# A graph kernel's last pass: neighbour rows summed with one-hot matmuls on a split table, and only the leftovers gathered

## The chip, the cores and the metric

The kernel runs on one core of a Trainium2 chip. The metric is the time of one execution on the device in microseconds (us), as the median of several runs. The profile is of one further execution.

## The reference

A graph has 3125 nodes with 128 features each and 103125 directed edges (`src`, `dst`, sorted by `dst`, a self loop for every node). Four graph layers follow one another. Each normalises the features, cuts them at zero, computes something per node from its neighbours and adds it to the features:

- layer 0: attention with eight heads and an embedding per edge type
- layer 1: three graph attention convolutions, one after the other, and a log-softmax
- layer 2: attention with edge features, then a layer norm
- layer 3: a plain normalised sum over the neighbours

Only layer 3 is concerned here:

```python
def _L3_gnn_ref(edge_index, embedding):
    ...
    row = jnp.concatenate([edge_index[0], loop])
    col = jnp.concatenate([edge_index[1], loop])
    deg = jax.ops.segment_sum(jnp.ones_like(row, dtype=embedding.dtype), row, num_segments=N)
    deg_inv_sqrt = jnp.where(deg > 0, jax.lax.rsqrt(jnp.maximum(deg, 1.0)), 0.0)
    norm = deg_inv_sqrt[row] * deg_inv_sqrt[col]
    msgs = norm[:, None] * embedding[row]
    return jax.ops.segment_sum(msgs, col, num_segments=N)
    ...
h = jnp.maximum(_layernorm(x, axis=-1), 0.0)
x = x + _L3_gnn_ref(edge_index, h)
```

## The kernel before

**Blocks, runs, turns.** The nodes are sorted by their number of edges, and 128 of them, one on each partition, make a block; there are `NB` = 25 blocks. A node's edges are cut into runs of 64 slots (`RUN`); `runs_of` reads from a table in SBUF which runs belong to a block. A node with fewer edges has its slots filled up with the number of one spare row, so that every slot of every partition names some row of a table in HBM.

**Six passes.** Each layer or convolution is a pass over all blocks, in a `with nc.Block()` of its own with one instruction stream per engine, and all engines meet between two passes. Each pass reads its neighbours' rows from a table in HBM (`table[0]` to `table[5]`), computes a block, and stores the block's rows to the next table, or to `out` in the last pass, by an indirect DMA that GpSimd issues (`scatter`, L1712).

- Passes 0, 4 and 5 are `edge_pass`: GpSimd fetches every slot by indirect DMAs, one for each slot column, 128 rows at a time (L1884). Eight columns make a chunk. A chunk lands in one of three places `land_a`, `land_b`, `land_c`, each in two halves of four columns; the pairs of a block's chunks go to a and b, the rest to c (`walk`, `walk_numbered`). Before it fills a place again, GpSimd waits until its halves are free (`rows_free_...`).
- Passes 1 to 3 are `conv_pass`, which gets most rows in another way. The table is loaded whole into SBUF, and VectorE splits it into three bfloat16 parts (`split`). For each run, a list has for each of the table's 25 tiles of 128 rows at most one neighbour of each node (`el_loc`); SP loads it, spread to all partitions (800 KB), VectorE turns it into one-hot matrices (`onehots`, L2164), and TensorE multiplies them with the parts (L2352), which fetches the rows. What is left over of a run stands in a second list (`el_ovf`): its first 13 columns (`FIRST`) are gathered by indirect DMAs to `land_a` (L2123), and the rest in turns of 8 (`MORE`) to `land_r` (L2138), as many as the run needs, at least one (`rturn`). SP copies `land_r` to `rows_r` (L2081) before VectorE uses it. VectorE then weighs rows with a softmax, with products over whole tiles (L2204).

**The last pass** is `edge_pass(5, ...)` with `start_l3`, `chunk_l3` and `after_l3`. Its table has rows of 128 floats that already hold the source's norm. For every half chunk, VectorE waits for the landing, sums the four rows with a reduction (L1621), frees the half and adds the sum to `acc` (L1624). After a block, `after_l3` multiplies by the target's norm (L1535), adds to the node's features (L1538), and copies the target rows' numbers (L1349); then GpSimd stores. GpSimd gathers block b before it stores block b - 1. TensorE and ScalarE have no part in this pass.

```python
def chunk_l3(dve, ch, b, x, t):
    for h in BODIES[x]:
        dve.wait_ge(landed(x, h), t * (16 * HALF) + 16 * HALF)
        dve.tensor_reduce(part[:], rows_of(x, h, D)..., AX.X, ALU.add)...
        dve.sem_inc(s(f"rows_free_{x}{h}"), 1)
        dve.tensor_tensor(acc[:], acc[:], part[:], ALU.add)...
```

## Time and profile before

| what | value |
|---|---|
| median of 3 timed runs | 9714.17 us (9713.4 to 9723.11) |
| the profiled execution | 9695.11 us, span 9693.4 us |
| busy: GpSimd (POOL) | 5447.7 us, 56% |
| busy: VectorE (DVE) | 4712.5 us, 49% |
| busy: TensorE (PE) | 2422.0 us, 25% |
| busy: ScalarE (ACT) | 1377.4 us, 14% |
| mean granted TensorE clock | 0.571 of full speed |

Times count from the start of the span. An engine is busy while it runs an instruction; register, branch, semaphore and DMA-issuing instructions of the other engines are not counted, but an indirect DMA on GpSimd (DMA_INDIRECT) is, for as long as GpSimd writes its descriptors; the data lands later. In a line of instructions, L1884 is line 1884 of the kernel file, out<-in are the names in the program, and what stands in brackets or behind the bar is the idle time before, with what ended it ("issue" is nothing that the profile shows, POOLq is GpSimd's own sequencer, which handles waits and registers). The passes end at about 3190 (pass 0), 4330, 5460 (passes 1 and 2), 6670 (pass 3) and 8292 us (pass 4); the last pass is what follows.

### The profile page before, as it was taken

How to read it: one execution, taken by the hardware profiler on the slowest of the kernel's cores; microseconds unless marked ns; L12 is line 12 of the kernel's file. 1: busy time of each engine (PE TensorE's matmuls, PEld its weight loads, DVE VectorE, ACT ScalarE, POOL GpSimd, SP SyncE). 2: the span in 40 equal slices, each digit the busy share in tenths (PEclk: the TensorE clock that was granted, in tenths of full speed). 3: DMA queues.
4: the chain of work that ended last, by engine and by line, in shares of the span. 5: the costliest groups of instructions: out<-in, count | busy, mean ns of one | idle time of the engine just before them, and what ended most of it. 6: DMA issues, size and time to landing. Idle time of an engine off the chain costs nothing. (4 is left out here: it accounts for less than half of the span.)

```text
span 9693.4 us, 86247 instructions
## 1 busy us (share of the span) xinstructions
PE 2422.0 (25%) x13871; PEld 1758.6 (18%) x13872; DVE 4712.5 (49%) x11034; ACT 1377.4 (14%) x3118; POOL 5447.7 (56%) x5485
## 2 busy tenths in 40 slices
PE   4240455555444323322333312221000000000000
PEld 3230133332222223322333211110000000000000
DVE  9477344444444545545455556664454444222222
ACT  0210011111111112221222212221111111000000
POOL 0001345554444567766777677776666555566666
PEclk9999555555555555555555555555555555555555
DMA  0121133333233334454344433444222212222212
GB/s 17 28 48 18 52 77 83 84 82 71 73 72 73 78 85 86 86 76 88 84 86 84 78 76 74 71 68 49 52 51 49 47 45 48 38 46 47 46 45 44
DMA packets 367915, 606.98 MB, mean 63 GB/s; under 512 B 204086, under 2 KB 226275, under 8 KB 367739
## 3 DMA queue, kind: packets, MB, share of 16 engines
q0 software_dynamic: 172320, 399.83, 25.0%
q1 hardware_dynamic: 161098, 166.66, 5.4%
q10 hardware_dynamic: 34449, 40.02, 1.3%
q14 instruction: 38, 0.31, 0.0%
q8 instruction: 10, 0.16, 0.0%
HBM read 528.97 MB, written 25.36 MB: 57 GB/s over the span
## 5 line engine op out<-in xcount | busy, mean ns | idle before, releaser
L2123 POOL DMA_INDIRECT land_a<-table,run_now x1014 | 1453.6, 1434 | 353.5 <-issue 278.1
L1884 POOL DMA_INDIRECT land_b<-table,idx_b x936 | 918.1, 981 | 347.8 <-issue 270.6
L1884 POOL DMA_INDIRECT land_a<-table,idx_a x936 | 915.5, 978 | 348.6 <-issue 265.7
L1884 POOL DMA_INDIRECT land_c<-table,idx_c x912 | 898.1, 985 | 334.3 <-issue 244.9
L2138 POOL DMA_INDIRECT land_r<-table,idx_r x744 | 823.9, 1107 | 271.9 <-issue 223.5
L1322 PE MATMUL bank<-ident,hid 128*128 128x128 f32 x175 | 78.0, 446 | 3124.7 <-PEq L1321 1312.1
L2352 PE MATMUL bank<-tab,oh 128*128 128x136 bf16 x5850 | 620.1, 296 | 497.4 <-PEq L2349 434.0
L1997 PE MATMUL bank<-rel,onehot 64*128 64x128 f32 x1856 | 510.9, 451 | 682.6 <-PEq L1995 479.4
L2352 PEld LDWEIGHTS bank<-tab,oh 128*128 128x128 bf16 x5850 | 580.9, 136 | 551.3 <-issue 548.8
L1997 PEld LDWEIGHTS bank<-rel,onehot 64*128 64x128 f32 x1856 | 450.0, 324 | 1011.2 <-issue 1011.2
L1322 PEld LDWEIGHTS bank<-ident,hid 128*128 128x128 f32 x175 | 31.9, 182 | 3222.0 <-issue 3222.0
L2204 DVE TENSOR_TENSOR prod<-rows,wt 128x4864 f32<-128x4864 f32 x75 | 392.0, 5226 | 451.3 <-DVEq L2203 432.2
L1576 DVE TENSOR_TENSOR kk<-bank,own 128x512 f32<-128x512 f32 x232 | 160.5, 692 | 868.8 <-DVEq L1586 584.6
L2217 DVE TENSOR_TENSOR prod<-prod 128x512 f32<-128x512 f32 (+4 forms) x654 | 539.1, 824 | 16.8
L1712 POOL DMA_INDIRECT table<-stage,stage_i x150 | 150.9, 1006 | 445.7 <-POOLq L1711 395.0
L2283 ACT ACTIVATE rows<-bank 128x408 f32<-128x408 f32 (+1 forms) x702 | 302.4, 489 | 621.4 <-ACTq L2282 614.7
L1561 ACT ACTIVATE sc<-top 128x8 f32<-128x8 f32 x232 | 48.5, 209 | 2128.5 <-ACTq L1560 1673.0
L1580 DVE TENSOR_REDUCE sc<-kk 128x32 f32<-128x512 f32 x464 | 318.5, 686 | 43.9 <-issue 2.3
L1576 DVE TENSOR_TENSOR kk<-work,own 128x512 f32<-128x512 f32 x232 | 160.9, 693 | 365.1 <-DVEq L1597 197.9
L1879 POOL COPY idx_c<-run_now 128x8 int32 x114 | 24.2, 213 | 553.6 <-PEq L2008 373.2
L967 POOL DMA_INDIRECT rec<-rec_id,at_i x26 | 24.7, 948 | 493.9 <-POOLq L966 493.9
L1571 DVE TENSOR_REDUCE work<-prod 128x136 f32<-128x1224 f32 x116 | 274.8, 2369 | 17.0
(400 smaller groups left out, 6486.0 us busy)
## 6 DMA issues: line engine op xcount, KB each, us to landing
loc<-el_loc SPq DMA_DIRECT2D x78, 800.0 KB
rows_r<-land_r SPq DMA_DIRECT2D x93, 544.0 KB
typ<-el_typ SPq DMA_DIRECT2D x232, 128.0 KB
attr<-in_edge_attr ACTq DMA_DIRECT2D x75, 343.8 KB
land_a<-table,run_now POOLq DMA_INDIRECT x1014
land_a<-table,idx_a POOLq DMA_INDIRECT x936
land_b<-table,idx_b POOLq DMA_INDIRECT x936
land_c<-table,idx_c POOLq DMA_INDIRECT x912
```

The costliest lines, as they stand in the source:

```text
L1571: dve.tensor_reduce(work[:, SLOTS, 0:HV], prod[:].rearrange("p s c -> p c s"), AX.X, ALU.add).then_inc(ch.semaphore, ch.one())
L1576: dve.tensor_tensor(kk[h][:], keys, slots(queries, HALF), ALU.mult).then_inc(ch.semaphore, ch.one())
L1580: dve.tensor_reduce(sc[:, h * HALF:(h + 1) * HALF, :], kk[h][:].rearrange("p s (h d) -> p s h d", h=HEADS), AX.X, ALU.add).then_inc(ch.sem ...
L1712: pool.indirect_dma_start(target, bass.IndirectOffsetOnAxis(ap=stage_i[0:rows].bitcast(U32), axis=0), stage[0:rows], None).then_inc(s("tab ...
L1884: pool.indirect_dma_start(rows_of(x, h, width)[:, n, :], None, source, bass.IndirectOffsetOnAxis(ap=idx[x][:, c:c + 1].bitcast(U32), axis= ...
L1997: last = pe.matmul(ps_rel[h][:, c * D:(c + 1) * D], onehot[mine, :, c], rel[mine], start=c == 0, stop=False, skip_group_check=True)
L2123: pool.indirect_dma_start(land_a[:, c, :], None, source, bass.IndirectOffsetOnAxis(ap=run_now[:, c:c + 1].bitcast(U32), axis=0)).then_inc( ...
L2138: pool.indirect_dma_start(land_r[:, c, :], None, source, bass.IndirectOffsetOnAxis(ap=idx_r[:, c:c + 1].bitcast(U32), axis=0)).then_inc(s( ...
L2204: dve.tensor_tensor(prod[:, 0:n].rearrange("p s (h d) -> p s h d", h=HEADS), of[:, :, 0:D].rearrange("p s (h d) -> p s h d", h=HEADS), wt[ ...
L2217: dve.tensor_tensor(prod[:, 0:half], prod[:, 0:half], prod[:, half:2 * half], ALU.add).then_inc(ch.semaphore, ch.one())
L2283: act.activation(rows[:, g * BANKC:g * BANKC + m].rearrange("p s w -> p (s w)"), ps_got[g % PSB][:, 0:m * W1], ACT.Copy).then_inc(s(f"bank ...
L2352: last = pe.matmul(ps_got[g % PSB][:, c * W1:(c + 1) * W1], oh[:, g * BANKC + c], tab[:, g * BANKC + c, x], start=x == 0, stop=x == 2, ski ...
```

## The change

The last pass is no longer an `edge_pass`. A new function `sum_pass` handles it, with the lists of the convolution passes. Here a row needs no weight before it is summed, so TensorE adds the fetched rows up in PSUM: 25 matmuls per run, each of one one-hot tile with the 384 columns of its table tile's three parts, 13 into one bank and 12 into another. VectorE adds both banks' parts to `sum_c`. GpSimd gathers the 13 and the turns of 8 as in the convolution passes; VectorE sums them straight from `land_a` and `land_r`, without the copy by SP. `after_l3` reads `sum_c` instead of `acc`; `start_l3`, `chunk_l3` and the buffers `acc` and `part` of `edge_buffers` go away, and the buffers of pass 4 are given back before the last pass. The core of the diff:

```diff
         def after_l3(dve, ch, b, wait, meanwhile):
-            dve.tensor_scalar(tmp[:], acc[:], dis[:, bass.ds(b, 1)], None, ALU.mult).then_inc(ch.semaphore, ch.one())
+            dve.tensor_scalar(tmp[:], sum_c[:], dis[:, bass.ds(b, 1)], None, ALU.mult).then_inc(ch.semaphore, ch.one())
...
-        def chunk_l3(dve, ch, b, x, t):
-            for h in BODIES[x]:
-                dve.wait_ge(landed(x, h), t * (16 * HALF) + 16 * HALF)
-                dve.tensor_reduce(part[:], rows_of(x, h, D).rearrange("p s c -> p c s"), AX.X, ALU.add).then_inc(ch.semaphore, ch.one())
-                dve.wait_ge(ch.semaphore, ch.count)
-                dve.sem_inc(s(f"rows_free_{x}{h}"), 1)
-                dve.tensor_tensor(acc[:], acc[:], part[:], ALU.add).then_inc(ch.semaphore, ch.one())
...
+        def sum_pass(number, stage, target):
...
+            halves = [range(0, NB // 2 + 1), range(NB // 2 + 1, NB)]
+            sizes = [min(BANKC, NB - g) for g in range(0, NB, BANKC)]
+            loc = sb("loc_l3", [P, PC * P], F16)
+            oh = sb("oh_l3", [P, PC, P], BF16)
+            tab = sb("tab_l3", [P, NB, 3, D], BF16)
+            whole = [sb(f"whole{k}_l3", [P, BANKC, D]) for k in range(2)]
+            rest = sb("rest_l3", [P, BANKC, D])
+            land_a, land_r = sb("land_a_l3", [P, FIRST, D]), sb("land_r_l3", [P, MORE, D])
+            part = sb("part_l3", [P, D])
+            ps_sum = [bank[1 + k][:, 0:3 * D] for k in range(2)]
...
+                    load_list(0)
+                    load_loc(0)
+                    for g, m in enumerate(sizes):
+                        sp.wait_ge(s(f"whole_free{g % 2}"), 1)
+                        sp.sem_inc(s(f"whole_free{g % 2}"), -1)
+                        sp.dma_start(whole[g % 2][:, 0:m], source[g * BANKC * P:(g * BANKC + m) * P].rearrange("(k p) w -> p k w", p=P)).then_inc(s(f"whole_in{g % 2}"), 16)
+                    total = sp.value_load(rbounds[0:1, NB:NB + 1], min_val=2, max_val=RMAX)
+                    with sp.Fori(1, total) as r:
+                        load_list(r)
+                        load_loc(r)
+                    load_loc(total)
...
+                    def gathers(b):
+                        r0, r1 = runs_of(pool, b)
+                        with pool.Fori(r0, r1) as r:
+                            turns = turns_of_overflow(pool, r)
+                            pool.wait_ge(s("list_in"), 16)
+                            pool.sem_inc(s("list_in"), -16)
+                            pool.wait_ge(s("land_a_free"), 1)
+                            pool.sem_inc(s("land_a_free"), -1)
+                            pool.tensor_copy(run_now[:], run_idx[:]).then_inc(ch.semaphore, ch.one())
+                            pool.wait_ge(ch.semaphore, ch.count)
+                            pool.sem_inc(ch.semaphore, -ch.clear())
+                            pool.sem_inc(s("list_free"), 1)
+                            for c in range(FIRST):
+                                pool.indirect_dma_start(land_a[:, c, :], None, source,
+                                                        bass.IndirectOffsetOnAxis(ap=run_now[:, c:c + 1].bitcast(U32), axis=0)).then_inc(s("got_a_l3"), 16)
+                            with pool.Fori(0, turns) as i:
+                                pool.wait_ge(s("land_r_free"), 1)
+                                pool.sem_inc(s("land_r_free"), -1)
+                                pool.tensor_copy(idx_r[:], run_now[:, bass.ds(i * MORE + FIRST, MORE)]).then_inc(ch.semaphore, ch.one())
+                                pool.wait_ge(ch.semaphore, ch.count)
+                                pool.sem_inc(ch.semaphore, -ch.clear())
+                                for c in range(MORE):
+                                    pool.indirect_dma_start(land_r[:, c, :], None, source,
+                                                            bass.IndirectOffsetOnAxis(ap=idx_r[:, c:c + 1].bitcast(U32), axis=0)).then_inc(s("got_r_l3"), 16)
+                    gathers(0)
+                    with pool.Fori(1, NB) as b:
+                        gathers(b)
+                        scatter(pool, stage, target)
+                    scatter(pool, stage, target, TAIL)
...
+                    def onehots():
+                        dve.wait_ge(s("loc_in"), 16)
+                        dve.sem_inc(s("loc_in"), -16)
+                        dve.tensor_scalar(oh[:].rearrange("p c n -> p (c n)"), loc[:], iota_p[:], None, ALU.is_equal).then_inc(ch.semaphore, ch.one())
+                        dve.wait_ge(ch.semaphore, ch.count)
+                        dve.sem_inc(s("oh_ready"), 1)
+                        dve.sem_inc(s("loc_free"), 1)
...
+                    def add_landed(of, free):
+                        dve.tensor_reduce(part[:], of.rearrange("p s c -> p c s"), AX.X, ALU.add).then_inc(ch.semaphore, ch.one())
+                        dve.wait_ge(ch.semaphore, ch.count)
+                        dve.sem_inc(s(free), 1)
+                        dve.tensor_tensor(sum_c[:], sum_c[:], part[:], ALU.add).then_inc(ch.semaphore, ch.one())
+                        dve.wait_ge(ch.semaphore, ch.count)
+                    def chunks(b):
+                        dve.tensor_copy(sum_c[:], blk(own0, b, 0, D)).then_inc(ch.semaphore, ch.one())
+                        dve.wait_ge(ch.semaphore, ch.count)
+                        dve.sem_inc(ch.semaphore, -ch.clear())
+                        r0, r1 = runs_of(dve, b)
+                        with dve.Fori(r0, r1) as r:
+                            turns = turns_of_overflow(dve, r)
+                            t0 = dve.value_load(rstart[0:1, bass.ds(r, 1)], min_val=0, max_val=RMAX * RUN // MORE)
+                            for k in range(2):
+                                dve.wait_ge(s(f"sum_ready{k}"), 1)
+                                dve.sem_inc(s(f"sum_ready{k}"), -1)
+                                for x in reversed(range(3)):
+                                    dve.tensor_tensor(sum_c[:], ps_sum[k][:, x * D:(x + 1) * D], sum_c[:], ALU.add).then_inc(ch.semaphore, ch.one())
+                                    dve.wait_ge(ch.semaphore, ch.count)
+                                dve.sem_inc(s(f"sum_free{k}"), 1)
+                            dve.wait_ge(s("got_a_l3"), r * (16 * FIRST) + 16 * FIRST)
+                            add_landed(land_a[:], "land_a_free")
+                            onehots()
+                            dve.sem_inc(ch.semaphore, -ch.clear())
+                            with dve.Fori(0, turns) as i:
+                                dve.wait_ge(s("got_r_l3"), (t0 + i) * (16 * MORE) + 16 * MORE)
+                                add_landed(land_r[:], "land_r_free")
+                                dve.sem_inc(ch.semaphore, -ch.clear())
+                    for name in ["land_a_free", "land_r_free"]:
+                        dve.sem_inc(s(name), 1)
+                    onehots()
+                    for g, m in enumerate(sizes):
+                        split(g, m)
+                    chunks(0)
+                    def finish(b, stored):
+                        after_l3(dve, ch, b, lambda: dve.wait_ge(s("table_stored"), stored), None)
+                        dve.wait_ge(ch.semaphore, ch.count)
+                        dve.sem_inc(ch.semaphore, -ch.clear())
+                    with dve.Fori(1, NB) as b:
+                        finish(b - 1, 16 * (before_this - 1) + 16 * b)
+                        chunks(b)
+                    finish(NB - 1, 16 * (before_this + NB - 1))
...
+                    def sum_rows(of_pass=False):
+                        pe.wait_ge(s("oh_ready"), 1)
+                        pe.sem_inc(s("oh_ready"), -1)
+                        for k, tiles in enumerate(halves):
+                            pe.wait_ge(s(f"sum_free{k}"), 1)
+                            pe.sem_inc(s(f"sum_free{k}"), -1)
+                            for c in tiles:
+                                if of_pass and c % BANKC == 0:
+                                    pe.wait_ge(s("tab_ready"), 1)
+                                    pe.sem_inc(s("tab_ready"), -1)
+                                last = pe.matmul(ps_sum[k], oh[:, c], tab[:, c].rearrange("p x d -> p (x d)"),
+                                                 start=c == tiles[0], stop=c == tiles[-1])
+                            last.then_inc(s(f"sum_ready{k}"), 1)
+                    total = pe.value_load(rbounds[0:1, NB:NB + 1], min_val=2, max_val=RMAX)
+                    sum_rows(True)
+                    with pe.Fori(1, total):
+                        sum_rows()
...
-        edge_pass(5, D, table[5], start_l3, chunk_l3, after_l3, None, None, None, stage2, out)
+        with ExitStack() as scope:
+            (run_idx, run_now, idx, msk, left2, typ, typ_d, onehot, feat, ft, sc, sh, wt, sw,
+             kk, work, prod, land) = edge_buffers(scope, 4)
+            edge_pass(4, D, table[4], start_l2, chunk_l2, after_l2, act_copy_l2, None,
+                      lambda pe: pe_project(pe, wo2[:], D), stage2, table[5], features=True, copies=True)
+        sum_pass(5, stage2, out)
```

## Rows read from the trace of the kernel before

**Rows 1.** Windows by stage: pass 3 and the last pass (header first).
```profile
core 0: us, PE busy (x) PEld busy (x) DVE busy (x) ACT busy (x) POOL busy (x), PEclk, DMA share, GB/s
5460.00:6670.00 1210.00, 266.80 (x2114) 218.19 (x2113) 729.21 (x1654) 257.33 (x517) 835.30 (x685) 0.55 0.42 71
8292.00:9693.00 1401.00, 0.00 (x0) 0.00 (x0) 328.25 (x564) 0.00 (x0) 940.14 (x1095) 0.50 0.24 45
```

**Rows 2.** Groups of instructions in the last pass: busy us, mean ns | idle before, releasers.
```profile
L1884 POOL DMA_INDIRECT land_a<-table,idx_a x312 | 298.0, 955 | 116.7 <-issue 87.1 <-POOLq L1881 13.6 <-POOLq L1876 8.8
...
L1624 DVE TENSOR_TENSOR acc<-acc,part 128x128 f32<-128x128 f32 x232 | 69.3, 299 | 34.0
L1712 POOL DMA_INDIRECT out<-stage,stage_i x25 | 25.6, 1024 | 13.6 <-issue 7.0 <-POOLq L1711 6.3 <-POOLq L1861 0.3
...
L1879 POOL COPY idx_c<-run_now 128x8 int32 x38 | 7.6, 199 | 42.3 <-DVEq L1623 39.3 <-issue 3.0
```

**Rows 3.** Timeline of GpSimd, ends of the last pass: start us, us, instruction [idle before].
```profile
8301.38 0.24 POOL L1865 COPY run_now<-run_idx 128x66 int32<-128x66 int32 x1 [9.10 <-POOLq L1861]
...
9678.29 0.94 POOL L1884 DMA_INDIRECT land_c<-table,idx_c  x1 [0.30 <-issue]
...
9686.80 1.57 POOL L1712 DMA_INDIRECT out<-stage,stage_i  x1 [6.26 <-POOLq L1711]
```

**Rows 4.** The page's costliest groups over the whole execution.
```profile
L2123 POOL DMA_INDIRECT land_a<-table,run_now x1014 | 1453.6, 1434 | 353.5 <-issue 278.1
...
L2138 POOL DMA_INDIRECT land_r<-table,idx_r x744 | 823.9, 1107 | 271.9 <-issue 223.5
...
L2352 PE MATMUL bank<-tab,oh 128*128 128x136 bf16 x5850 | 620.1, 296 | 497.4 <-PEq L2349 434.0
...
L1571 DVE TENSOR_REDUCE work<-prod 128x136 f32<-128x1224 f32 x116 | 274.8, 2369 | 17.0
```

**Rows 5.** Timeline of one run in pass 3, GpSimd and SP.
```profile
5581.18 0.26 POOL L2118 COPY run_now<-run_idx 128x72 int32<-128x72 int32 x1
...
5598.56 0.21 POOL L2134 COPY idx_r<-run_now 128x8 int32 x1
...
5608.33 0.95 POOL L2138 DMA_INDIRECT land_r<-table,idx_r  x1 [0.30 <-issue]
...
5611.23 0.48 SPq L2081 DMA_DIRECT2D rows_r<-land_r  x1
...
5614.56 0.19 POOL L2134 COPY idx_r<-run_now 128x8 int32 x1 [5.28 <-POOLq L2133]
```

**Rows 6.** Timeline in pass 3: a one-hot and a product beside gathers.
```profile
5548.56 1.05 DVE L2164 TENSOR_SCALAR oh<-loc,iota_p 128x3200 bf16<-128x3200 f16 x1 [0.26 <-DVEq L2163]
5548.92 1.51 POOL L2138 DMA_INDIRECT land_r<-table,idx_r  x1 [0.31 <-issue]
5549.96 5.23 DVE L2204 TENSOR_TENSOR prod<-rows,wt 128x4864 f32<-128x4864 f32 x1 [0.35 <-DVEq L2203]
5550.73 5.27 POOL L2138 DMA_INDIRECT land_r<-table,idx_r  x1 [0.30 <-issue]
```

**Rows 7.** Timeline at the start of pass 3: first list copy, the split's ends.
```profile
5508.82 0.24 POOL L2118 COPY run_now<-run_idx 128x72 int32<-128x72 int32 x1 [12.59 <-POOLq L2117]
...
5512.93 0.58 DVE L2174 CAST tab<-whole 128x408 bf16<-128x408 f32 x1 [0.35 <-DVEq L2171]
...
5542.29 0.23 DVE L2183 CAST tab<-rest 128x136 bf16<-128x136 f32 x1
```

**Rows 8.** Timeline of the last run of pass 3: last gather, transfer of its rows.
```profile
6620.17 0.94 POOL L2138 DMA_INDIRECT land_r<-table,idx_r  x1 [0.30 <-issue]
...
6627.88 0.47 SPq L2081 DMA_DIRECT2D rows_r<-land_r  x1
```

**Rows 9.** Windows late in pass 3: a turn of mostly filling, the last run.
```profile
6568.00:6572.00 4.00, 0.00 (x0) 0.00 (x0) 0.00 (x0) 1.24 (x1) 2.87 (x4) 0.50 1.03 44
...
6584.50:6627.30 42.80, 8.78 (x78) 6.99 (x78) 26.33 (x60) 9.50 (x19) 30.15 (x25) 0.58 0.67 67
```

More of the change, by code:

```diff
@@ L1230, in edge_buffers @@
             landing = {(x, q): bb(f"land_{x}{q}", [P, HALF * W0]) for x, q in PLACES}
-            return lists + masks + types + feats + scores + values + (landing, bb("acc", [P, D]), bb("part", [P, D]))
+            return lists + masks + types + feats + scores + values + (landing,)
         def rows_of(x, q, width):
@@ L2382, in program @@
         (run_idx, run_now, idx, msk, left2, typ, typ_d, onehot, feat, ft, sc, sh, wt, sw,
-         kk, work, prod, land, acc, part) = edge_buffers(of_l0, 0)
+         kk, work, prod, land) = edge_buffers(of_l0, 0)
         edge_pass(0, W0, table[0], start_l0, chunk_l0, after_l0, act_copy_l0, None, pe_to_conv1, stage1, table[1],
```

75 lines of the change are left out of this document (64 added, 11 removed).

## The prediction

> **What bounds the kernel now.** I read the windows by stage first, then the groups of instructions of the last pass, then its timeline. In the last stretch of 1401 us only GpSimd is busy for most of the time, 940.14 us; VectorE has 328.25 us, ScalarE and TensorE nothing, and the 16 DMA engines a share of 0.24 [rows 1]. So GpSimd's issuing sets the pace: 312 gathers like the row shown for land_a, 312 for land_b and 304 for land_c, 928 in all, each near 0.955 us with some 0.3 us before the next [rows 2]. Waiting for VectorE is a small part: the 38 index copies for land_c waited 39.3 us for it in total [rows 2]. In the timeline the pass's work on GpSimd runs from 8301.38 (first list copy) to the end of the last gather at 9678.29 + 0.94 = 9679.23, that is 1377.9 us, then comes a last store at 9686.80 [rows 3]. The span ends at 9693.4. The profiled execution took 9695.1, 19 us (0.2%) below the median 9714.2 of the timed runs; the sum below is made in the profiled execution and its difference is taken off the median.
>
> **What the change removes and puts on GpSimd.** The 928 gathers go, with their index copies. What comes is what the three convolution passes already do with the same lists: per run of a block 13 gathers, and per turn 8. On the page those passes have 1014 and 744 such gathers together [rows 4]. 1014 / 39 = 26 groups of 13 a pass, one of them fetched ahead for nothing (the code of these passes calls the fetch once more after the last block; the new pass does not), so 25 runs; 744 / 24 = 31 turns. New: 25 x 13 + 31 x 8 = 573 gathers for 928.
>
> **What one run costs GpSimd.** The third convolution pass shows a run without much disturbance. From its list copy at 5581.18 to the index copy of its turn at 5598.56 the 13 gathers took 17.4 us; the turn took from there to the end of the last gather, 5608.33 + 0.95 = 5609.28, 10.7 us [rows 5]. A store of a block's result is 1.02 us and 0.3 us of issuing [rows 2], 1.3 us. That makes 29.4 us for a run with one turn. Beside it VectorE builds the next one-hot matrix once a run: the gather that ran then took 1.51 us where its neighbours take 0.95 [rows 5, 6], so 0.6 us more: 30.0 us. From both sides: nothing, if the one-hot falls between gathers, or its whole 1.05 us. By the Trainium skill (SBUF — State Buffer, section "Who interferes with whom") a tensor_scalar of VectorE in a fast two-port mode takes the port pair that it shares with GpSimd for its whole length and the one that comes second blocks fully; this speaks against moving one-hots beside gathers. By that rule the price would be up to 1.05 us a run, 26 us in all where I put 15. The row lies between the two, and I go by the row.
>
> **Turns beyond the first.** 31 - 25 = 6, at 10.7 us each, 64 us. There is one land_r buffer now, filled by GpSimd and summed by VectorE directly, so before each such turn GpSimd waits until the turn before it has landed and is reduced; its next list and its next 13 gathers are queued behind that wait, and nothing else is. Landing: from 5609.28 to 5611.23, when the transfer waiting for it was issued, 1.95 us [rows 5]. The reduction over 8 rows is 1024 elements; 1224 take 2369 ns [rows 4], so 2.0 us. With 0.2 us of restart 4.2 us, for five of the six. In the convolution passes, where a transfer sits in between, this wait was 5.28 us [rows 5], an upper end; the lower is landing alone, 2 us.
>
> **The start.** VectorE splits the table into three bfloat16 parts before anything can be summed. In the third convolution pass the list copy was at 5508.82, the first instruction of the split began at 5512.93, the last ended at 5542.29 + 0.23 = 5542.52, 33.7 us after the copy [rows 7]. Rows are 128 wide here instead of 136, 6% less of 29.6 us: 32 us. Then six additions from PSUM, 0.30 us each like the additions of 128 columns, at most the 0.69 us of 512 columns read from PSUM; a reduction of 13 x 128 = 1664 elements, 3.2 us; its addition; the next one-hot; the reduction of land_r, 2.0 us [rows 2, 4, 6]: with the gaps 10 us. So land_r comes free 42 us after the list copy, while GpSimd has its first turn out after 17.4 + 10.7 = 28.1: a wait of 14 us, once. If VectorE has to wait more, it is this term that grows.
>
> **What lies beside.** TensorE: 5850 matmuls of 136 columns were busy for 620.1 us, 0.106 us each, in stages of which the third had a granted clock of 0.55 [rows 1, 4], near the lower of its two levels. 384 columns are 0.30 us, 25 of them 7.5 us a run. They start as soon as the one-hot is built, in the run before, and have until VectorE's next sums, some 15 us later. If that cover were gone, it is 7.5 us a run, 190 us. VectorE has in a run 1.8 us of PSUM sums, 3.2 + 2.0 us of reductions, 1.05 us of one-hot, about 3 us of copies, products and small additions: 11 us of 30, all after landings, so nothing of it is on the path while land_a is free before GpSimd wants it again. In the last runs the turn lands 6620.17 + 0.95 to 6627.88, 6.8 us late [rows 8], reduction and finish of the block follow until about 13 us into the next run, the sums until 19, land_a arrives at about 22 and is free at 26, 4 us before GpSimd's next run. SP's list and location loads wait for VectorE only, not for GpSimd's stores, and have a whole run.
>
> **The sum.** 25 x 30.0 - 1.3 (one store comes after the last gather) + 64 + 14 + 5 x 4.2 = 848 us for 1377.9 us: 530 us less. The start of the pass has a list of 36 KB for one of 33 KB and one more large load, I take 2 us; at the end 7.6 us lie between the last gather and the last store now [rows 3], and with a landing of 6.8 us [rows 8], a reduction of 2.0 and the block's finish it is near 12: 4 us. 524 us less: 9171 in the profiled execution, 9190 as a median. Its own range: 9140 (no waits for land_r, no stretched gathers, -50) to 9240 (the whole one-hot, and a 1.3 us gap at each run while GpSimd loads its registers, +50).
>
> **Rivals.**
> - The DMA engines become the bound. The lists are filled up with one and the same spare row, and where most of a gather is filling the engines are busy at a share of 1.03 while they move 44 GB/s [rows 9], 1.5 us for 64 KB, more than GpSimd's 1.25. For it: the last run of the third convolution pass had a share of 0.67 over 42.8 us, 28.7 us of 30. Against it: that run had the rows_r copy as well, and a run without much filling has far less (0.42 is the mean of that whole stage, 1210 us [rows 1], 20 us a run). If half of the gathers, 287, were served at 1.6 us where GpSimd issues one each 1.25, that is +100 us, 9290. Chance 0.12.
> - The pace of the convolution passes stays. Lists and gathers are the same; the third pass took 1210 us with its start [rows 1]. From its first list copy [rows 7] to its end it took 1161; then the gain is 1378 - 1161 - 6 = 211 us, 9500. Against it: in that pass gathers of 5.27 us stand beside products of 5.23 us on VectorE [rows 6], and these products have no counterpart here. Chance 0.07.
> - Slower: every landing is waited for. land_a and land_r are single buffers; if VectorE comes to each landing late, because the block's finish and PSUM sums stand ahead of it, GpSimd stops after all 25 + 31 groups. It decides from 530 / 56 = 9.4 us a group. With the late landing of 6.8 us, the reduction of 3.2 and the sums of 1.8, 12 us a group: 848 - 35 + 672 = 1485, with the ends 113 us more than now, 9830. For it: six of these waits exist for certain. Against it: the 13 gathers of the next run stand between two uses of land_r, and a turn between two of land_a. Chance 0.04, 0.01 of which ends near no change.
> - That fewer gathers are saved than counted is shut out by the lists, which are those of the convolution passes, and in the code nothing in their counts depends on the pass. That the pass is faster than its own range (landings hidden, no gaps): 0.04.
>
> **How the numbers follow.** Forecast 0.73, DMA bound 0.12, old pace 0.07, serial landings 0.04, faster still 0.04. The likeliest gives 9190. For 8 in 10 the range takes in the forecast's own range with a little below it and the DMA case: 9130 to 9300. A measurement of this kernel tells 0.2% from no change; all cases but the slow one lie beyond: faster 0.96, within 0.2% 0.01, slower 0.03.
>
> **What would show it.** In the profile after: 573 gathers in the last pass instead of 928 with a mean still near 0.96 us (if it is above 1.1, VectorE's port or the DMA engines hold them); one-turn runs every 30 us between list copies; GpSimd's index copies of a turn waiting for VectorE only six times, once about 14 us; TensorE's sums finished before VectorE asks. If GpSimd's list copies wait for land_a in most runs, the third rival is at work; if the DMA share is near 1 over whole runs, the first.

## The result, and the profile after

The changed kernel takes 9231.1 us (median of 8 runs, 9221.9 to 9247.3) where the kernel before, beside it, takes 9713.8 us (9699.6 to 9723.5): ratio 0.9507, 95% interval 0.9496 to 0.9517. That is 483 us less; the forecast was 524 us less, 9190. The profiled execution took 9237.7 us.

Windows by stage of the changed kernel, the third convolution pass and the last pass (the last pass from the fourth pass's last store to the end of the span; columns as in [rows 1]):

```profile
core 0: us, PE busy (x) PEld busy (x) DVE busy (x) ACT busy (x) POOL busy (x), PEclk, DMA share, GB/s
5475.00:6683.00 1208.00, 271.03 (x2111) 222.97 (x2110) 729.16 (x1654) 257.40 (x517) 833.16 (x682) 0.55 0.42 71
8310.00:9236.00 926.00, 165.23 (x625) 76.97 (x625) 266.49 (x433) 0.00 (x0) 591.82 (x655) 0.58 0.42 68
```

The third convolution pass is what it was [rows 1]. The last pass has 926 us for 1401, and GpSimd's busy time fell from 940 to 592 us; GpSimd is still the busiest by far. TensorE's 625 matmuls are 165 us of it, 6.6 us a run.

Groups of instructions in that last pass (busy us, mean ns of one | idle before, and what ended it), to be set beside [rows 2]:

```profile
L2431 POOL DMA_INDIRECT land_a_l<-table,run_now_l x325 | 309.4, 952 | 122.8 <-issue 108.2 <-POOLq L2428 11.4 <-POOL run_now_l L2426 2.6
L2440 POOL DMA_INDIRECT land_r_l<-table,idx_r_l x248 | 243.4, 981 | 90.5 <-issue 79.8 <-POOLq L2438 7.8 <-POOL idx_r_l L2436 1.6
...
L2426 POOL COPY run_now_l<-run_idx_l 128x72 int32<-128x72 int32 x25 | 6.5, 259 | 44.2 <-POOLq L2425 37.0 <-issue 7.1
L2436 POOL COPY idx_r_l<-run_now_l 128x8 int32 x31 | 6.1, 198 | 43.1 <-POOLq L2435 43.0
...
L2482 DVE TENSOR_REDUCE part_l<-land_a_l 128x128 f32<-128x1664 f32 x25 | 73.5, 2938 | 117.8 <-DMA land_a_l<-table,run_now_l 109.9 <-issue 7.2 <-DVE sum_c L2501 0.7
L2482 DVE TENSOR_REDUCE part_l<-land_r_l 128x128 f32<-128x1024 f32 x31 | 58.2, 1877 | 248.7 <-DMA land_r_l<-table,idx_r_l 219.5 <-issue 25.6 <-DVEq L2507 3.6
```

325 + 248 = 573 gathers stand for 928, at nearly the same length each. Most of what the forecast lacked is in the two rows of copies. Ahead of the list copies (L2426) there are 44.2 us of idle, of which 7.8 lie ahead of the first; the forecast had nothing for the other 36.4. Ahead of the index copies (L2436) there are 43.1 us, where it had 35.

Timeline of GpSimd in the changed kernel: the first list copy, an undisturbed run between two list copies, a late list copy, and the last store (start us, us, instruction [idle before]), beside [rows 3] and [rows 5]:

```profile
8319.42 0.24 POOL L2426 COPY run_now_l<-run_idx_l 128x72 int32<-128x72 int32 x1 [7.76 <-POOLq L2425]
...
8527.80 0.26 POOL L2426 COPY run_now_l<-run_idx_l 128x72 int32<-128x72 int32 x1
...
8557.45 0.26 POOL L2426 COPY run_now_l<-run_idx_l 128x72 int32<-128x72 int32 x1
...
9149.77 0.30 POOL L2426 COPY run_now_l<-run_idx_l 128x72 int32<-128x72 int32 x1 [8.98 <-POOLq L2425]
...
9206.56 0.94 POOL L2440 DMA_INDIRECT land_r_l<-table,idx_r_l  x1 [0.30 <-issue]
...
9224.23 1.57 POOL L1694 DMA_INDIRECT out<-stage,stage_i  x1 [15.42 <-POOLq L1693]
```

From the first list copy to the end of the last gather (9207.50) it is 888.1 us, forecast 848; from there to the end of the span (9236.0) 28.5 us, forecast 18. A run with one turn that nothing disturbs takes 8557.45 - 8527.80 = 29.65 us, forecast 30.0. So the run is right, and the excess is in waits. The list copy at 9149.77 has 8.98 us of idle ahead of it, which the profile puts down to L2425, the wait for land_a. GpSimd's sequencer divides this time (durations in ns, then first and last start):

```profile
L2423 POOLq EVENT_SEMAPHORE  x1: 13/13/13, 9145.2 to 9145.2; - x1
...
L2425 POOLq EVENT_SEMAPHORE  x1: 17/17/17, 9149.6 to 9149.6; - x1
```

It came past the wait for its list (L2423) only at 9145.2, held up till then by its own register steps, and past the wait for land_a at 9149.6. So about half of the 8.98 us, 4.3, was waiting for land_a. VectorE's timeline beside it shows why land_a was late:

```profile
9119.89 0.23 DVE L2490 COPY sum_c<-own_l 128x128 f32 x1 [0.35 <-issue]
9141.81 0.94 DVE L2501 TENSOR_TENSOR sum_c<-bank,sum_c 128x128 f32<-128x128 f32 x3 [21.69 <-issue]
9145.41 0.94 DVE L2501 TENSOR_TENSOR sum_c<-bank,sum_c 128x128 f32<-128x128 f32 x3 [2.66 <-DVEq L2499]
9146.59 2.94 DVE L2482 TENSOR_REDUCE part_l<-land_a_l 128x128 f32<-128x1664 f32 x1 [0.24 <-DVE sum_c L2501]
...
9156.15 0.23 DVE L2490 COPY sum_c<-own_l 128x128 f32 x1 [0.35 <-issue]
9159.56 0.62 DVE L2501 TENSOR_TENSOR sum_c<-bank,sum_c 128x128 f32<-128x128 f32 x2 [3.18 <-DVEq L2499]
```

Between its copy of sum_c and its first bank sum VectorE stood idle for 21.69 us in one run and for 3.18 us in the next, with the same few register instructions between them. The view of line 833 (a load of the block's bounds), for VectorE's sequencer in the first of these two runs and then in the second (durations in ns, min/median/max):

```profile
L833 DVEq FUSED_REGOPS  x2: 700/700/700, 9120.6 to 9123.5; - x2
L833 DVEq TENSOR_LOAD <-rbounds x1: 700/700/700, 9122.1 to 9122.1; - x1
L833 DVEq SEQ_ASSERT  x1: 690/690/690, 9124.9 to 9124.9; - x1
...
L833 DVEq FUSED_REGOPS  x2: 53/122/190, 9156.5 to 9157.0; - x2
L833 DVEq TENSOR_LOAD <-rbounds x1: 312/312/312, 9156.6 to 9156.6; - x1
L833 DVEq SEQ_ASSERT  x1: 23/23/23, 9157.2 to 9157.2; - x1
```

From 9120.6 on each step takes 0.70 us and starts 1.40 us after the one before; an assertion of 0.023 us takes 0.690. Some 16 such steps make the 22 us. I call this a stretch of slow steps. It is not VectorE's alone: in the same stretch GpSimd's register instructions at the top of its loop step in the same beat (its last one ends at 9144.5), and both are free of it at the same time. In the last pass of the changed kernel there are some ten to a dozen such stretches, and the full ones run for about 38 us from the first slow step of any engine to the last. Divided as above, the 36.4 us ahead of the list copies are 8 us of waiting for land_a, in five runs, and some 28 us ahead of that wait, nearly all in runs where GpSimd's own steps are slow.

### The profile page after: what moved, and what is told of

Its sections match the earlier page's. It is cut to its first block and busy times, and to the rows that moved or that the text cites. A ratio compares the mean times of both kernels' runs of the same rounds, so it can differ in the third digit from the quotient of the medians.

```text
span 9236.0 us, 85804 instructions
## 1 busy us (share of the span) xinstructions
PE 2599.5 (28%) x14496; PEld 1847.4 (20%) x14497; DVE 4651.2 (50%) x10903; ACT 1376.7 (15%) x3118; POOL 5094.1 (55%) x5045
## 5 line engine op out<-in xcount | busy, mean ns | idle before, releaser
L1866 POOL DMA_INDIRECT land_b<-table,idx_b x624 | 618.8, 992 | 231.3 <-issue 184.2
L1866 POOL DMA_INDIRECT land_a<-table,idx_a x624 | 616.9, 989 | 231.8 <-issue 178.3
L1866 POOL DMA_INDIRECT land_c<-table,idx_c x608 | 605.4, 996 | 222.5 <-issue 164.5
L2431 POOL DMA_INDIRECT land_a_l<-table,run_now_l x325 | 309.4, 952 | 122.8 <-issue 108.2
L2548 PE MATMUL bank<-tab_l,oh_l 128*128 128x384 bf16 x625 | 165.2, 443 | 713.9 <-PEq L2543 247.2
```

What stands on the lines that cost most here:

```text
L1866: pool.indirect_dma_start(rows_of(x, h, width)[:, n, :], None, source, bass.IndirectOffsetOnAxis(ap=idx[x][:, c:c + 1].bitcast(U32), axis= ...
L2431: pool.indirect_dma_start(land_a[:, c, :], None, source, bass.IndirectOffsetOnAxis(ap=run_now[:, c:c + 1].bitcast(U32), axis=0)).then_inc( ...
L2548: last = pe.matmul(ps_sum[k], oh[:, c], tab[:, c].rearrange("p x d -> p (x d)"), start=c == tiles[0], stop=c == tiles[-1])
```

## The experiments

The runs were made in four groups, each beside the kernel before, which took 9597, 9607, 9674 and 9599 us in them (9714 in the first measurement); so ratios to it are compared. The times inside the last pass are read from each profiled execution, as above; the idle time ahead of copies is GpSimd's before its list and index copies, the first list copy left out.

| kernel | median us | ratio (95%) | passes 1 to 3 | last pass | list copy to last gather | idle ahead of copies in it | behind it |
|---|---|---|---|---|---|---|---|
| changed kernel | 9231.1 | 0.9507 (0.9496 to 0.9517) | 3489 | 925 | 888.1 | 79.5 | 28.5 |
| the same again | 9140.8 | 0.9512 (0.9497 to 0.9528) | 3448 | 944 | 909.0 | 106.6 | 26.7 |
| padding spread | 9068.5 | 0.9451 (0.9436 to 0.9467) | 3404 | 905 | 878.0 | 70.9 | 18.2 |
| few sums | 9112.9 | 0.9495 (0.9479 to 0.9511) | 3439 | 909 | 873.6 | 66.1 | 26.4 |
| first run | 9132.6 | 0.9516 (0.9496 to 0.9535) | 3443 | 931 | 893.2 | 85.1 | 28.6 |
| no one-hot | 9123.1 | 0.9507 (0.9491 to 0.9522) | 3445 | 922 | 886.3 | 86.0 | 27.3 |
| loads moved | 9124.1 | 0.9502 (0.9486 to 0.9518) | 3444 | 925 | 890.4 | 81.8 | 26.4 |
| spread, loads moved | 9035.9 | 0.9399 (0.9383 to 0.9415) | 3414 | 915 | 888.0 | 81.8 | 18.0 |
| two buffers | 9188.2 | 0.9502 (0.9487 to 0.9518) | 3464 | 912 | 878.1 | 67.4 | 25.3 |
| all of these | 9099.7 | 0.9403 (0.9387 to 0.9418) | 3454 | 914 | 877.0 | 63.9 | 27.8 |
| gathers alone | 9172.5 | 0.9483 (0.9464 to 0.9501) | 3459 | 902 | 867.9 | 67.0 | 25.2 |
| blocks written out | 9137.2 | 0.9514 (0.9496 to 0.9533) | 3441 | 942 | 907.4 | 106.9 | 26.0 |

**The changed kernel again.** It is the measure for the rest.

> The changed kernel once more, on the chip of the next three, as their measure: 0.95 of the kernel before; in the trace the last pass some 888 us from first list copy to end of last gather and a tail near 28 us, with VectorE's 22 us stretches of slow register steps in the late runs.

Its ratio is that of the first measurement. Inside, the pass from list copy to last gather came to 909.0 us, 21 more than in the first profile, and its list copies stood right behind a reduction of land_a in eight runs, with 59 us of idle ahead of them (25 of these waiting for land_a), where the first profile has five runs and 29 us (8). So stretches of slow steps fall differently in each execution, and a pass time alone has an uncertainty of some 20 us; below I go by the whole time for gains and by the pass for what waits.

**The padding spread.** The code that makes the lists puts 48 rows in place of one:

```
- memset(fill, (NPAD - 1) * RUN + 1)
+ hi = p >> 3; j = min((p >> 1) - 4 * hi, 2)
+ fill[p, 32:] = (hi * 128 + 125 + j) * RUN + 1
```

> All the padding slots of the overflow lists point at one table row; here they point at 48 padding rows, at most four partitions to a row; nothing else is changed. Theory A (the padding gathers of late runs fill the DMA engines, and while they are full and for some 20 us after, the sequencers of VectorE, GpSimd and SyncE step once in 1.40 us in place of once in 0.1 us; this is what makes land_a late): the 22 us idle stretches of VectorE ahead of its bank sums go, the waits of the list copies for land_a go (29 us after the first), the last pass comes to 845 to 860 us from first list copy to end of last gather (888 in the changed kernel), the tail behind it to some 18 us (28.5), the whole to 9180 or less, with whatever the convolution passes gain beside it. Theory B (TensorE's new burst of 25 matmuls in each run slows the sequencers): padding is no matter, the last pass stays within 10 us of 888 and the tail near 28. Theory C (VectorE's order of work and the single landing buffers, not the DMA engines): no change either, 9231.

```profile
8153.32:9058.20 904.88, 160.62 (x625) 75.41 (x625) 265.92 (x433) 0.00 (x0) 594.48 (x655) 0.58 0.22 70
```

That is the window of its last pass, and the next lines are GpSimd's waits in it (us in total, times, longest) and, from the view of line 834, one kind of VectorE's register steps:

```profile
POOL idx_r_l L2456 <- POOLq L2455: 36.7, 6, 17.9
POOL run_now_l L2446 <- POOLq L2445: 34.2, 6, 7.7
...
L834 DVEq SEQ_ASSERT  x25: 2/23/1380, 8197.4 to 9016.0; - x25
```

The DMA engines' share fell from 0.42 to 0.22 for the same gathers and bytes, so the padding did fill them. Theory A falls nevertheless: the slow steps are still there (an assertion of 1.38 us), and the list copies in five late runs still have 26.5 us of idle ahead of them. The gain is real, 0.6% of the kernel before, some 55 us, but lies mostly elsewhere: 34 to 40 us in the three convolution passes, against the three kernels of the same group whose lists are as before, and in the last pass 7 us in the waits for land_r (the five behind the first 3.7 to 3.8 us each, for 4.2 to 5.7). The tail is 18.2 us, as forecast; in this execution no stretch of slow steps fell on the last run, so that part cannot be given to the padding alone.

The kernel before with the same edit:

> The kernel before with the same 48 padding rows in its overflow lists (which its last pass does not read). The changed kernel gained 54 us by them: some 35 us ahead of the last pass and 20 in it. If the first part is the convolution passes' padding gathers, the kernel before gains 25 to 45 us too, all ahead of its last pass, and its last pass stays within 5 us of itself. If the gain ahead of the last pass was chance or the chip, nothing moves.

Ratio 0.9964 (0.9952 to 0.9977), 36 us less at the medians. Passes 1 to 3 took 3406 us, 38 to 42 less than in the two kernels of the same group with one padding row (the changed kernel, and the one with loads moved; both differ from the kernel before in the last pass only), and the last pass 1399 us, for 1402 in the profile before. So the padding cost the kernel before as much in these passes, and it is not part of what this change did.

**Is it the new work beside the gathers?** First TensorE's burst:

```
- for c in tiles:
+ for c in tiles if of_pass else (tiles[0], tiles[-1]):
```

> After the first run TensorE does only the first and last matmul of each of the two banks, 4 in place of 25; the other tiles' first neighbours are left out of the sum. Theory A (full DMA engines slow the sequencers): the slow steps stay where they are, the pass stays within 10 us of 888, the time within 10 us of 9231. Theory B (TensorE's burst does it): no slow steps of VectorE, pass 845 to 860 us, tail some 18 us, 9180. My forecast put TensorE's 7.5 us in a run beside other work: neither theory expects a gain from the missing matmuls as such.

121 matmuls are left of 625, and the slow steps are there, 135 of them on VectorE as against 137 in the changed kernel (register steps of 0.60 to 0.78 us). Theory B falls. The pass, 873.6 us, is 14 below the first profile where theory A had it within 10, with 25 us of idle ahead of the list copies for 36 and 59; the whole time is that of the changed kernel within the intervals. So the 25 matmuls of a run cost nothing that the intervals tell.

Then the one-hot tiles:

```
- onehots()
+ wait(loc_in, 16); oh_ready += 1; loc_free += 1
```

> VectorE builds the one-hot tile of the first run only; the other 24 are left out, so that the sums of first neighbours after the first run are not the reference's. My forecast has each at 0.6 us on GpSimd's path (a gather of 1.5 us beside it in place of 0.96): 24 x 0.55 to 0.6 = 13 to 14 us less in the pass, 9217. If the gathers' issue were blocked for the whole 1.05 us: 25 us less, 9206. If late runs wait for land_a anyway, what is saved in those runs comes back as wait: 6 to 9 us less.

```profile
L2431 POOL DMA_INDIRECT land_a_l<-table,run_now_l x325 | 308.8, 950 | 123.7 <-issue 113.2 <-POOLq L2428 9.6 <-POOL run_now_l L2426 0.9
L2440 POOL DMA_INDIRECT land_r_l<-table,idx_r_l x248 | 234.9, 947 | 90.5 <-issue 81.6 <-POOLq L2438 5.5 <-POOL idx_r_l L2436 1.6
```

The gathers took 309.4 + 243.4 = 552.8 us with the one-hots and 543.7 without: 9.1 us for 24 one-hots, 0.38 us each, where I had taken 0.6. In the whole time it is not seen: what is saved is within the chance of the waits.

Then all of the new work at once:

```
  # after the first run
- load_loc(r); onehots(); sum_rows(); sums from the banks
```

> After the first run of the last pass SyncE loads no more tile lists, VectorE builds no more one-hot tiles and adds no more bank sums, and TensorE does nothing; the sums of first neighbours after the first run are left out. What is left is GpSimd's gathers and VectorE's reductions of what lands. My forecast has the left-out work on the path with 0.6 us a run (the gathers beside the one-hot): pass 888 to 909 less 15, less what the late land_a costs (29 to 59 us): some 830 to 845. If the left-out work (the 0.8 MB tile list of each run among it) slows the gathers or VectorE more than that: below 825. If the slow register steps come from TensorE's bursts or the tile list's load they are gone; if GpSimd's own loop brings them, they stay as in the kernel before.

```profile
8257.38:9159.20 901.82, 9.42 (x25) 2.46 (x25) 195.69 (x258) 0.00 (x0) 584.49 (x655) 0.50 0.36 47
...
L834 DVEq SEQ_ASSERT  x25: 23/23/709, 8301.7 to 9124.5; - x25
```

TensorE has 25 matmuls left (columns as above), and the pass still takes 867.9 us, above the 830 to 845 that I had for it. The ratio is 0.9483 for 0.9507 and 0.9512: all of TensorE's and VectorE's new work, the tile lists of 0.8 MB a run among it, is worth some 25 us on the path, as far as two timed runs tell (the intervals just touch). The list copies still have 29 us of idle ahead of them, of which only 1 us is waiting for land_a: the rest is GpSimd's own. The slow steps stay without it, in some ten stretches again, mostly 60 to 65 us apart. They begin mostly with GpSimd's first register steps of a run. So neither the bursts nor the tile lists nor the one-hots bring them.

The next suspect was the jump back to the top of the block loop, behind which most of them begin:

```
- with pool.Fori(1, NB) as b:      # and the same on VectorE
+ for b in range(1, NB):
```

> The changed kernel with the loop over the 25 blocks of the last pass written out on GpSimd and VectorE, so that neither jumps back from one block to the next; the loops over a block's runs and over a run's turns stay. In the traces so far a slow stretch begins nearly always with GpSimd's first register steps after it has jumped back to the top of that loop, and VectorE's part of it right after its own jump back. If the jump back brings the slow steps: none or few in the last pass, the list copies wait for land_a no more, pass 845 to 860 us, tail some 18, 30 to 45 us faster than the changed kernel (ratio 0.947). If it has nothing to do with the jumps: some ten stretches of 38 us as before, pass 875 to 909, ratio 0.951. If straight code is fetched late itself: slower, with idle of another shape.

```profile
L834 DVEq SEQ_ASSERT  x25: 23/23/694, 8244.6 to 9099.9; - x25
```

Ratio 0.9514, pass 907.4 us, eight list copies behind a late reduction of land_a, with 60 us of idle ahead of them: as the second run of the changed kernel. So this jump does not bring the slow steps; the loops over runs and turns still jump. Nor does the loading of instructions: between 8400 and 9220 us the changed kernel, full of slow steps there, has packets on these two DMA queues alone (packets, MB, share of the engines), and none on the queues that carry instructions elsewhere in the trace:

```profile
q0 software_dynamic: 17915, 36.72, 36.4%
q1 hardware_dynamic: 6542, 19.96, 6.8%
```

The Trainium skill (Runtime: NRT & Kernel Launch, section "Instruction fetch mechanics") has a taken branch wait for a DMA fetch when its target lies outside a small window. The trace does not agree with this as the cause here, as the slow steps stand where no instructions are fetched, and stay (0.694 us) with the block loop written out.

The eight late list copies do differ from those of the changed kernel in one way. In one of them GpSimd was past the wait for its list 9 us before the copy:

```profile
L2423 POOLq EVENT_SEMAPHORE  x1: 700/700/700, 8650.3 to 8650.3; - x1
...
8660.41 0.29 POOL L2426 COPY run_now_l<-run_idx_l 128x72 int32<-128x72 int32 x1 [9.01 <-POOLq L2425]
```

With the loop written out GpSimd has fewer register steps (40 slow ones in the pass for 81), and some 54 of the 60 us are waiting for land_a, for 8 and 25 us in the two profiles of the changed kernel. What GpSimd no longer lost itself, it then waited for VectorE.

What brings the slow steps stays open. The trace does show where they are and are not: the same step in the kernel before, VectorE's in the first attention pass and in the third convolution pass, and GpSimd's in the last pass:

```profile
L834 DVEq SEQ_ASSERT  x25: 5/23/729, 1123.6 to 3138.3; - x25
...
L834 DVEq SEQ_ASSERT  x25: 23/23/23, 5545.1 to 6627.9; - x25
...
L834 POOLq SEQ_ASSERT  x25: 18/18/709, 8298.7 to 9639.6; - x25
```

None in the convolution pass; some in the first attention pass and in the last pass of the kernel before already. So they did not come with the change, and were not in the pass from which I took the length of a run. GpSimd's gathers are in every variant, so no run rules them out; but the third convolution pass has as many, a third of the 1014 and 744 [rows 4], and VectorE's step is quick there, so gathers as such do not explain them. Whether an execution that is not recorded has them cannot be told, since each time here comes with records.

**The first wait.**

```
- for g in 0..8: split(g)
- chunks(0)
+ split(0..3); add land_a; split(4, 5); add land_r; split(6..8); banks
```

> In the first run of the last pass VectorE reduces what has landed between the groups of the table's split (land_a after four of the seven, land_r after six), not behind them all. If the 17.5 us in which GpSimd's first index copy waited were the price of the split alone, the wait goes and the whole is 17 us shorter, some 9214. If VectorE was that much behind in any case, the wait moves to the list copy or index copy of the second run: 9231.

```profile
POOL idx_r_l L2436 <- POOLq L2435: 28.2, 6, 5.8
...
8196.87 70.65 SPq L2400 DMA_DIRECT2D whole_l<-table  x9
8268.46 0.36 SPq L2388 DMA_DIRECT2D run_idx_l<-el_ovf  x1
...
8270.50 0.24 POOL L2426 COPY run_now_l<-run_idx_l 128x72 int32<-128x72 int32 x1 [12.71 <-POOLq L2425]
```

The first line is from GpSimd's waits, the others from the timeline of SyncE and GpSimd. The split has nine groups, not the seven of the expectation. The first index copy's wait fell from 17.5 to 4.3 us, and the second run's list copy waits 12.7 us instead, but for another reason than either expectation had: the first run has three turns, the split's last three groups now stood behind the landing of all three, and SyncE, which loads the table's groups one after the other as buffers come free, issued the last of the nine only at 8267 and the second run's list behind it. The list copy follows that list's landing. Ratio 0.9516: no gain. Whether the first wait can be saved by an order that does not hold the list back stays open.

**Less ahead of land_a, and a second buffer.** First, eight register steps are moved behind the reduction of land_a:

```
- turns, t0 = loads; bank sums; add land_a; onehots
+ bank sums; add land_a; onehots; turns, t0 = loads
```

> The changed kernel with only this edit: VectorE loads a run's turn count and start behind its reduction of land_a, not ahead of its bank sums. Theory A' (register steps of 1.4 us on VectorE make land_a late): 8 of 18 steps leave the path, 11 us in each disturbed run; GpSimd's waits for land_a (29 us in five late runs) fall below 8, the tail by some 10 us: 30 us faster than the changed kernel. Rival (the disturbed stretch ends when it ends, however many steps VectorE has in it; or land_a is late because its rows land late): within 8 us of the changed kernel.

9124.1 us beside 9140.8 for the changed kernel in the same group, ranges 9117 to 9140 and 9137 to 9150; the intervals of the ratios overlap. Three list copies stand behind a reduction of land_a, with 22 us of idle, for eight and 59 there and five and 29 in the first profile. That is between the two expectations: it points to the register steps on VectorE, but 17 us do not settle it. Then the second buffer:

```
+ land_a and run_now twice, used by even and odd blocks
```

> The changed kernel with two buffers for the first 13 gathers and for the list that they read, used in turn by even and odd blocks (written for lists in which each block has one run, as here); nothing else is changed. Theory (VectorE is stopped for some 20 us in every second or third run and one landing buffer hands that to GpSimd): the list copies wait for land_a no more (29 us in the first profile of the changed kernel, 59 in its second, beside the 8 us ahead of the first gathers), the last pass comes to 845 to 865 us (888 and 909), the whole is 30 to 45 us faster than the changed kernel, 9100 on the chip of the last four. Rival (VectorE is late for good, not now and then): the wait moves to the index copies, where land_r has one buffer still, and the pass stays within 10 us of 888 to 909.

Timeline in a stretch of slow steps, VectorE and GpSimd:

```profile
8676.83 0.26 POOL L2427 COPY run_now_l<-run_idx_l 128x72 int32<-128x72 int32 x1
...
8707.01 0.94 DVE L2503 TENSOR_TENSOR sum_c<-bank,sum_c 128x128 f32<-128x128 f32 x3 [23.41 <-issue]
...
8710.72 0.24 POOL L2427 COPY run_now_l<-run_idx_l 128x72 int32<-128x72 int32 x1 [4.73 <-POOLq L2426]
...
8711.80 2.94 DVE L2484 TENSOR_REDUCE part_l<-land_a_l 128x128 f32<-128x1664 f32 x1 [0.24 <-DVE sum_c L2503]
```

The list copy at 8710.72 no longer waits for VectorE: the rows of the run that began at 8676.83 are not reduced before 8711.80. Still it is 4.73 us late, with eight slow steps of GpSimd's own ahead of it. In the changed kernel a disturbed list copy stood 0.24 us behind the reduction of land_a in five runs (eight the second time); here no list copy waits for one, and eight are 1.6 to 4.7 us late all the same. So land_a's single buffer did carry VectorE's delay over, but the larger price is GpSimd's own slow steps: with the second buffer 26.6 us are left ahead of the list copies, and the 8 and 25 us of waiting for land_a are all that it took away. The ratio, 0.9502, is at most 0.1% below that of the changed kernel, not the 30 to 45 us that I expected: I had taken the whole idle time for VectorE's. The blocks written out took away GpSimd's part and left VectorE's; both edits together were not run. The wait did not move to the index copies (40.9 us for 43.0).

With the padding also spread in the full lists of the two attention passes:

> Padding spread over 48 rows in the overflow lists and in the full lists of the two attention passes, and VectorE's loads of a run's turn count and start (8 register steps) moved behind its reduction of land_a. Of the spread of the full lists: 0 to 40 us in the two attention passes. Of the moved loads, if VectorE's slow register steps ahead of its bank sums make land_a late (18 steps of 1.4 us there, then 10): the list copies' waits fall from 26 us to some 5, the last pass to 855 us. If land_a is late for another reason: 878 as with the spread alone. Whole, on the first chip's scale: 8990 to 9050, against 9068 with the overflow lists alone.

> Padding spread over 48 rows in both kinds of list, the two loads moved behind the reduction of land_a, and two buffers for the first gathers. If the parts add up: 105 us by the spread and the moved loads (9036 for 9141), 25 to 40 us by the second buffer: 9000 to 9010, ratio 0.937. If the second buffer only moves the wait: 9036, 0.940.

0.9399 and 0.9403, where the second was expected at 0.937 if the buffer helped: it adds nothing to the other edits. Both are 1.1% faster than the changed kernel, and 0.5% faster than the overflow lists' spread alone. In the profile of the first, 18 us of that lie in the first attention pass (2049 us for 2067) and 15 in the second (1555 for 1570), but five of its list copies stand behind a reduction of land_a, with 36 us of idle, so the moved loads did not do there what I expected of them. Spreading the padding in both kinds of list, with the loads moved, is the best version here: 9035.9 us, 6% below the kernel before.

## Why the prediction was right or wrong

**The runs: right.** 25 x 30.0 - 1.3 + 64 = 813 us without waits. The measured pass less its idle time ahead of copies is 888.1 - 79.5 = 809 us, and 802 the second time. Gathers kept their mean (0.952 and 0.981 us), 573 of them; an undisturbed run is 29.65 us.

**The one-hot: the price too high, without weight.** 0.38 us a run for 0.6; 9 us for 15. In the first profile eight one-hots began 0.3 to 0.4 us into a gather, and that gather took 1.51 to 1.58 us for 0.94, as the forecast has it; beside most others a gather took 1.12 to 1.32, and so the mean is lower. The rule that I weighed (the Trainium skill, SBUF — State Buffer, section "Who interferes with whom"), taken for the whole length of the one-hot, would be 1.05 us a run; the trace agrees that the gather is held, and has 0.6 us for it, not 1.05, even in those eight.

**The waits for land_r: a little low.** The first took 17.5 us where I had 14, the five others 25.5 us together where I had 21. 7 us of the five were the padding rows landing late; with spread padding they took 18.8.

**"Land_a is free 4 us before GpSimd's next run", and no gap while GpSimd loads its registers: these steps failed.** I counted VectorE's work in a run from its busy rows and landings, 11 us of 30, and gave the register instructions between them the length that they have in the third convolution pass. In the last pass they take 22 us in some runs. A margin of 4 us does not cover that, and GpSimd waited for land_a 8 us in the first profile and 25 in the second. The larger part of the idle time ahead of its list copies, some 28 and 34 us, is GpSimd's own register steps. The sum had nothing for them; only the upper end of the forecast's range did, with 1.3 us at each run, 32 us. That is near the measured size by luck, as the trace has no gap in most runs and 1.5 to 4.7 us in eight. With two buffers no list copy stood behind a reduction any more and 26.6 us were left; with spread padding 34 us were left, so late rows are not the reason. What the third rival has as its mark, list copies waiting for land_a, appeared in 5 to 8 runs of 25, not in most, and at 8 to 25 us of its 672.

**The ends.** The start took 8.7 us from store to list copy, 12 in my sum. The tail took 28.5 us, not 18: in the last run VectorE stood idle for 21.9 us ahead of its bank sums and the last store waited 15.42 us. In the two executions with spread padding alone or with moved loads it took 18.2 and 18.0, in the one with both and two buffers 27.8; it seems to be chance whether a stretch of slow steps falls there.

**The sum.** In the profiled execution the last pass is 925.3 us where the sum gives 878: 40 us in the pass, 10 in the tail, less 3 at the start, 47 together. The passes ahead of it ended 19 us later than in the profile before (8310.7 for 8291.3), though the change does not touch them, which makes the 66 us between 9171 and 9237.7. At the medians 41 us are missing, 0.4%.

**TensorE hidden: right.** 6.6 us a run for 7.5, and leaving out four fifths of the matmuls changed nothing that the intervals tell.

**The DMA engines as the bound: not in this pass.** The last run had a share of 0.78, but halving the share of the whole pass left the gathers' pace as it was. What the padding costs is 7 us of late landings in this pass and some 40 us in the convolution passes, where both kernels pay it; through which wait it acts there was not traced.

## What to carry to other kernels

Before a margin of a few microseconds is taken as cover, look at the idle time that the profile calls "issue" on the covering engine, in the stage where the new code will stand, and at the lengths of its register steps there; a run copied from another stage brings that stage's quiet with it. Filling a gather list with one row is not free: spreading the padding over 48 rows gained 0.4 to 0.6% here. A second buffer pays only as far as its owner isn't held up by the same thing. And a wait that the profile puts down to one semaphore can hide time that the waiting engine lost itself: look at when it reached the wait.

## What the runs showed of the hardware that I had not expected

Stretches of some 38 us in which the register, branch and semaphore steps of several engines take 0.70 us each and start 1.40 us apart, in place of 0.02 to 0.3 us, on a common beat, mostly 60 to 70 us apart in the last pass. Gathers already issued go on at their pace (0.94 us each, 0.30 between) and so do VectorE's sums. They do not depend on the DMA engines' share (0.42 or 0.22), on TensorE's bursts, on the tile lists, on the block loop's jumps or on instructions being loaded, and the kernel before has them too; their cause is open.

Gathers whose 128 partitions ask for one and the same row: with 48 rows in its place the DMA engines' share in the last pass fell from 0.42 to 0.22 at the same bytes (68 and 70 GB/s), and three passes of other work became some 40 us shorter.
